# Attention turn: value products issued in two blocks instead of four, value projections of a later tile right behind the second block

### What does this kernel compute?

```python
def _L0_attn_ref(x, Wqkv, bqkv, Wo, bo):
    B, S, D = x.shape
    H = HEADS
    hd = D // H
    qkv = x @ Wqkv.T + bqkv
    qkv = qkv.reshape(B, H, S, 3 * hd)
    q, k, v = jnp.split(qkv, 3, axis=-1)
    scores = jnp.einsum('bhsd,bhtd->bhst', q, k) * (1.0 / math.sqrt(hd))
    attn = jax.nn.softmax(scores, axis=-1)
    vals = jnp.einsum('bhst,bhtd->bhsd', attn, v)
    vals = vals.reshape(B, S, D)
    return vals @ Wo.T + bo
...
x = x + 0.5 * _L0_ffn_ref(_layernorm(x, axis=-1), L0_ffn_W_gate, L0_ffn_We_gate, L0_ffn_We_in, L0_ffn_We_out)
x = x + _L0_attn_ref(_layernorm(x, axis=-1), L0_attn_Wqkv, L0_attn_bqkv, L0_attn_Wo, L0_attn_bo)
x = x + 0.5 * _L0_ffn_ref(_layernorm(x, axis=-1), L0_ffn_W_gate, L0_ffn_We_gate, L0_ffn_We_in, L0_ffn_We_out)
```

### Which lines change?

In a turn the two value groups of tile c - 1, which stood in slices 0 and 1, both stand in slice 1, and the value projections of tile c + 3, which stood in slice 2, follow on them. The two groups of tile c, which stood in slices 5 and 7, both stand in slice 6. The matmuls themselves, their operands and the waits ahead of them are the same. The warm-up matmuls of the first turns stay in slice 2.

```diff
@@ -1480,12 +1480,13 @@
                         keep_warm(pe, 1)
                     if k == 0 and ok(c + 1):
                         max_t(it, c + 1)
-                    if k < 2 and ok(c - 1):
-                        values(it, c - 1, 1, k)
-                    if k == 2 and ok(c + 3):
+                    if k == 1 and ok(c - 1):
+                        values(it, c - 1, 1, 0)
+                        values(it, c - 1, 1, 1)
+                    if k == 1 and ok(c + 3):
                         v(it, c + 3)
-                        if ramp and not ok(c + 2):
-                            keep_warm(pe, 12)
+                    if ramp and k == 2 and ok(c + 3) and not ok(c + 2):
+                        keep_warm(pe, 12)
                     if k == 3 and ok(c - 2):
                         project(it, c - 2)
                     if it is None and c == TILES - 1:
@@ -1501,8 +1502,9 @@
                             logits(pe, 1, 2)
                     if it is None and c == TILES and k == 4:
                         ranks(pe, 1, 0, EARLY)
-                    if k in (5, 7) and ok(c):
-                        values(it, c, 0, (5, 7).index(k))
+                    if k == 6 and ok(c):
+                        values(it, c, 0, 0)
+                        values(it, c, 0, 1)
                     if k == 5 and ok(c + 4):
                         x_t(it, c + 4)
             for_turns(pe, turn)
```

### Where does the old version spend its time?

One profiled execution on the slowest core, in us unless ns is written; L12 is line 12 of the kernel. 1 busy time (PEld: TensorE's weight loads), 2 busy tenths in 40 slices (PEclk: granted clock), 3 DMA queues, 4 the chain that ended last, 5 costly groups with the idle time before them and its releaser, 6 DMA issues.

```text
span 642.3 us, 13170 instructions
## 1 busy us (share of the span) xinstructions
PE 559.3 (87%) x3612; PEld 386.9 (60%) x3613; DVE 445.9 (69%) x1037; ACT 366.9 (57%) x691; POOL 278.5 (43%) x621
## 2 busy tenths in 40 slices
PE   5977999999988999999999999998621999999960
PEld 5736888989755544455544445443411788888850
DVE  6694666666427788888888888885576466566636
ACT  3664555555300288888888888779400555555530
POOL 5026888888421111222332222111112588888830
PEclk9677999999998999999999999999955799999995
DMA  9532111111024344444444444411210111111106
GB/s 287 177 114 95 46 46 45 45 42 48 31 50 120 79 100 112 112 106 105 108 122 127 114 103 102 101 30 28 75 40 5 34 42 45 45 44 45 45 31 191
DMA packets 107897, 52.00 MB, mean 81 GB/s; under 512 B 72976, under 2 KB 94864, under 8 KB 107856
## 3 DMA queue, kind: packets, MB, share of 16 engines
q1 hardware_dynamic: 102736, 41.00, 24.7%
q0 software_dynamic: 5120, 10.50, 5.2%
HBM read 30.89 MB, written 20.58 MB: 80 GB/s over the span
## 4 chain that ended last, share of the span: by engine, by line
PE 60%; DVE 17%; issue 8%; POOL 6%; DMA 5%; ACT 3%; SPq 1%; POOLq 0%; DVEq 0%; ACTq 0%
PE MISC L1351 9%; PE S L1378 9%; PE PVB L1406 9%; DVE mx L1152 6%; PE ST L1391 5%; PE ST L1343 4%; PE S L1335 3%; PE S L1337 2%; PE ST L1337 2%; PE ST L1335 2%; PE S L1336 2%; PE ST L1336 2%; POOL big L572 2%; PE ST L1359 1%; POOL y_tok L582 1%
## 5 line engine op out<-in xcount | busy, mean ns | idle before, releaser
L1152 DVE TENSOR_REDUCE mx<-S 128x1 f32<-128x512 f32 x256 | 170.2, 682 | 34.8 <-PE S L1378 33.2
L777 ACT ACTIVATE big<-ST 128x1024 f32<-128x1024 f32 x128 | 130.4, 1021 | 28.7 <-PE ST L1391 26.9
L1378 PE MATMUL S<-stack,qz 128*128 128x512 f32 x256 | 116.0, 453 | 6.6 <-DMA stack<-qk_hop 1.7
L1092 DVE TENSOR_TENSOR big<-ST,big 128x512 f32<-128x512 f32 x80 | 55.3, 692 | 62.0 <-ACT big L749 48.1
L1351 PE MATMUL MISC<-w_exp,stack 128*128 x640 | 95.9, 292 | 2.7 <-DVE big L1101 2.7
L1378 PEld LDWEIGHTS S<-stack,qz 128*128 128x128 f32 x256 | 48.8, 191 | 74.8 <-DVE mx L1152 45.4
L572 POOL DMA_INDIRECT big<-x_tok,row_now x80 | 80.4, 1005 | 13.3 <-issue 13.3
L582 POOL DMA_INDIRECT y_tok<-big,row_now x80 | 79.7, 996 | 12.5 <-issue 10.7
L1351 PEld LDWEIGHTS MISC<-w_exp,stack 128*128 128x128 f32 x640 | 81.3, 190 | 3.5 <-issue 3.5
L1391 PE MATMUL ST<-stack,kz 128*128 128x512 f32 x256 | 81.6, 402 | 0.5 <-ACT big L777 0.3
L1095 DVE TENSOR_TENSOR stack<-ST,stack 128x512 fp32r<-128x512 f32 x80 | 55.3, 691 | 25.7 <-ACT stack L753 25.7
(11 more groups left out here) (198 smaller groups left out, 932.9 us busy)
## 6 DMA issues: line engine op xcount, KB each, us to landing
stack<-qk_hop SPq DMA_DIRECT2D x16, 512.0 KB, 4.1
qk_hop<-qk_hl SPq DMA_DIRECT2D x96, 64.0 KB, 1.9
big<-in_w_gate_up SPq DMA_DIRECT2D x8, 512.0 KB, 3.9
att_hop<-o_sb SPq DMA_DIRECT2D x16, 256.0 KB, 4.3
qz<-qk_hop SPq DMA_DIRECT2D x64, 48.0 KB
big<-in_w_down SPq DMA_DIRECT2D x8, 256.0 KB, 4.6
yg<-y_tok SPq DMA_DIRECT2D x16, 128.0 KB, 2.2
nd<-att_hop SPq DMA_DIRECT2D x32, 64.0 KB, 2.1
```

What stands on the lines that cost most here:

```text
L777: act.activation(prob[:, cp, b, :, :].rearrange("p c s -> p (c s)"), ST[k % 2][:, :], ACT.Exp, scale=HD ** -0.5).then_inc(a_exp, 1)
L1092: dve.tensor_tensor(h_act[:, c % 2, :], up_p[c % 2], s_act[:, c % 2, :], ALU.mult).then_inc(q.h, 1)
L1152: dve.tensor_reduce(mx[:, c % 2, u:u + 1], SB[u % 2][:, :], X, ALU.max).then_inc(a_max, 1)
L1378: pe.matmul(SB[u % 2][:, :], qz[:, b, P * ch:P * (ch + 1)], k_st(r), start=True, stop=True).then_inc(a_s, 1)
```

### What were the times without the change?

| | |
|---|---|
| time, median of 3 runs | 642.88 us (642.17 to 645.05) |
| the profiled execution's own time | 644.01 us |
| span of the profile | 642.3 us |
| granted TensorE clock, mean | 0.933 |
| TensorE busy (matmuls) | 559.3 us, 87% |
| VectorE busy | 445.9 us, 69% |
| ScalarE busy | 366.9 us, 57% |
| GpSimd busy | 278.5 us, 43% |

### Faster or slower?

The edit cost 3.6% of the run time.

| | before | after |
|---|---|---|
| time, median of 4 runs each on the same chip | 643.81 us (642.17 to 645.05) | 667.02 us (664.91 to 667.66) |
| ratio, 95% interval | | 1.036 [1.032, 1.039] |
| span of the profile | 642.3 us | 665.9 us |
| TensorE busy | 559.3 us | 562.7 us |
| VectorE busy | 445.9 us | 444.0 us |

What follows compares the result with a forecast made beforehand. The prediction took TensorE and VectorE, tied by two score buffers, to bound the turn together. About 1.6 us more VectorE idling over fourteen turns, 22 us, less about 1 us for the last two, gave 663 us, range 648 to 677.

Steps and rivals of the forecast that it cites:

- VectorE's idle time: In a steady turn, VectorE's idle time was to grow from 2.0 us to between 3.4 and 4, about 1.6 us more.
- 1.4 us of idle time behind slice 6's block: Behind slice 6's two value groups, 1.98 us together, VectorE was to idle about 1.4 us, a score reaching its maximum 0.45 us after starting.
- 1.2 us behind slice 1's: Slice 1's two groups and projections take 2.4 us; two combining operations hide part, leaving VectorE idle about 1.2 us.
- fourteen turns: Turns having both scores for maxima and values, each about 1.6 us longer: 22 us in all.
- the last two turns: Turns at the end that were only to save, taking about 1 us off the 22 us loss.
- Three switches of 0.2 us: On TensorE, two value groups and the projections' separate place go: 0.6 us saved a turn at best, if TensorE alone limits.
- the length of a block: TensorE work at one place in slices 6 and 1, starving VectorE when longer than its two stored maxima, 1.32 us.
- the reciprocal of 0.94 us: VectorE work ahead of slice 1's block, said to delay the preceding score matmul, so the block can't start early.
- The rival: TensorE sets the turn throughout, VectorE has slack; 0.6 us over 16 turns saved, 633 us; chance of faster 0.11.

### Why was the prediction right, and where it was coarse?

The prediction was slower, 663 us with a range of 648 to 677; the kernel took 667.0 us, 23 us more than before (ratio 1.036 [1.032, 1.039]).

**The main cause.** TensorE and VectorE are coupled by two score buffers. In a turn they have 14.7 and 12.9 us of work, and VectorE can have only two maxima, 1.3 us of work, in store. The change gathers 1.85 us of value products in slice 6 of the turn (of eight), and 1.75 us of them and 0.4 us of projections in slice 1, and takes work out of slices whose length VectorE's maxima then set: the slices that got work grew by 3.60 us, those that lost it shrank by only 2.01 us. VectorE idles for 3.7 us a turn instead of 1.85, and the turn grows from 14.92 to 16.52 us. What shows the cause is the pair of kernels with short maxima (each row maximum over 128 of the 512 columns, 0.29 instead of 0.68 us; TensorE's and ScalarE's work untouched): 633.2 us with the old placement, 634.0 us with the new one. There the slices that lost work gave back 3.91 us for 3.42 us taken (0.6 us of it a wait for GpSimd that the new placement removes). The loss of 23 us is there only with maxima that take long enough to bind.

**The size per turn.** The forecast had VectorE's idle time grow from 2.0 us a turn to between 3.4 and 4, about 1.6 us more, and the turn longer by as much. Counted the same way, as the turn less VectorE's busy time, it is 3.73 us, 1.7 us more, and the turn is 1.60 us longer. The forecast had 1.4 us of idle time behind slice 6's block and 1.2 us behind slice 1's; measured are 1.60 and 1.45 us. The forecast counted fourteen turns of it; at 1.60 us that is 22.4 us.

**The sum.** Its parts came out otherwise than forecast, and that the total is near is in part luck. The profiled spans differ by 23.6 us. 2.2 us of that stand before the fourth tile's normalised transpose (219.19 us before, 221.38 us after), of which 2.0 us are there at the first score matmul (195.9 against 197.9 us), up to which TensorE's work has the same order in both kernels; over all eight kernels this start lies between 195.4 and 197.9 us. Over the next twelve turns, to the transpose of the last tile (398.69 and 416.31 us), the changed kernel loses 15.4 us: nothing in the first two, in which the value products begin (it is 0.4 us ahead there), and 15.9 us in the other ten. From there to the last output projection (467.1 and 492.2 us) it loses 7.5 us more. 3.7 us of them fall in one turn, in which VectorE also does the statistics of four tiles for the next layer; 1.5 us of these are halved clock, of which the last section tells. Behind the last projection the changed kernel is 1.5 us faster, in work that wasn't changed. The prediction took 1 us off for the last two turns, which wasn't seen: from the last score matmul to the last projection the kernels take 36.2 and 36.0 us. Its own terms, 642.9 and 22 less 1 us, make 664 us and not 663.

**The saving.** Three switches of 0.2 us, 0.6 us a turn, were forecast at best and only if TensorE alone set the turn. With short maxima TensorE is busy 14.30 us of a turn in the old placement and 13.90 us in the new one: 0.40 us, so the step was right in kind and 0.2 us too large. (The turns differ by 0.48 us, but each holds a wait of 0.5 to 0.6 us for another engine.) At full length of the maxima this saving is buried in the wait for them. The TensorE matmul time of the value products fell by 4.7 us over the kernel (67.8 to 63.1 us busy), and nothing of it reached the end. The Trainium skill names a mechanism for the cost of a switch, on its page TensorEngine Tiling (Array Packing), section Key Properties: a change of tiling mode drains TensorE. The trace agrees: a score matmul holds TensorE for 0.23 us in front of another full-array matmul, for 0.32 us in front of a value group (128x32 tiles) and for 0.34 us behind one.

**The step that was coarse.** The prediction put the loss down to the length of a block, over the 1.3 us that two maxima last. That gives nearly the right holes, but it isn't the whole rule. With a score matmul between the two groups of each block, so that no maximum waited behind more than one group, the turn stayed at 16.48 us and the kernel at 668.5 us; VectorE idled 3.58 us in five holes instead of 3.72 in three. (The stretches between score matmuls, 1.88 and 1.43 us, were still over 1.3 us, so it shows that dividing a block inside its slice doesn't help, and not that length has no effect.) A reading that fits all the runs, but that none shows by itself: two buffers carry little of an advance from one slice into the next, so the turn is about a sum over slices of the longer of the two engines' work, and what counts is how evenly TensorE's extra work is spread over the 16 maxima.

**The reciprocal.** The prediction said that the reciprocal of 0.94 us, ahead of the block, keeps TensorE from starting it early. The trace agrees: TensorE waits 0.23 and 0.44 us for maxima ahead of slice 1's block. That isn't needed for the loss, though: with that block, projections included, moved to slice 0, beside the reciprocal, the turn was 15.96 us, against 15.84 us with it in slice 1 (both with the other two groups in their old places).

**The two blocks.** Slice 6's alone makes the turn 0.49 us longer and the kernel 651.7 us, slice 1's alone 0.92 us and 654.7 us. They sum to 1.41 us, and the change has 1.60 us. The two share slices that give time back: slices 7 and 0 shrink by 0.60 us with the first, by 0.91 us with the second and by only 1.3 us with both.

**The rival.** It was that TensorE sets the turn throughout and the time falls to 633 us. Its premise was wrong already for the kernel before: with short maxima three of its eight slices (4 to 6) were 0.74 us shorter together, so VectorE had set their length. That the turn stayed at 14.91 us there, as against 14.92, is chiefly because TensorE then waited 0.6 us for GpSimd in slice 7. And VectorE had no slack to give: its 2 us a turn were in the form of short holes, and bunching uses up more than that.

### What carries over to other kernels?

When two engines pass work through two buffers and both are over 85% busy, spread the work that only one of them has evenly over the hand-overs; saving switches by bunching it is worth a few tenths of a microsecond a turn, and cost 1.6 us here. Judge a placement slice by slice, by which engine's work is longer there: what a slice loses comes back only where that engine set its length. To test such a coupling, shorten the partner's operation in both versions, and see whether their difference stays; look also for new waits that the shortening brings, since a turn of unchanged length need not be set by the same engine.

### What did the runs show of the hardware?

Between 205 us and the last score matmul the granted clock fell once, and only in the three kernels that have both pairs of groups in slices 1 and 6 (one profiled execution of each kernel). In the turn in which VectorE also does the statistics of four tiles for the next layer, TensorE waits 1.56 us for a maximum, then 0.44 us, and then runs its block at half the clock. TensorE's timeline in the changed kernel:

```profile
424.95 0.50 PE L1378 MATMUL S<-stack,qz 128*128 128x512 f32 x1 [1.56 <-DVE mx L1152]
425.29 0.62 PE L1391 MATMUL ST<-stack,kz 128*128 128x512 f32 x2
...
426.36 0.63 PE L1378 MATMUL S<-stack,qz 128*128 128x512 f32 x1 [0.44 <-DVE mx L1152]
426.91 3.42 PE L1406 MATMUL PVB<-big,xn_v 128*32 128x512 f32 x16
```

And the same stretch by the microsecond (columns as in the first block of the result; the eighth value is the granted clock):

```profile
424.00:425.00 1.00, 0.05 (x1) 0.05 (x1) 0.96 (x5) 0.41 (x2) 0.00 (x0) 1.00 0.79 123
...
427.00:428.00 1.00, 1.00 (x8) 0.31 (x12) 0.69 (x1) 0.94 (x2) 0.00 (x0) 0.50 0.08 15
428.00:429.00 1.00, 1.00 (x8) 0.19 (x4) 0.00 (x0) 0.00 (x0) 0.45 (x1) 0.50 0.02 4
429.00:430.00 1.00, 1.00 (x8) 0.19 (x4) 0.00 (x0) 0.00 (x0) 0.00 (x0) 0.51 0.12 10
430.00:431.00 1.00, 1.00 (x38) 0.75 (x31) 0.00 (x0) 0.00 (x0) 0.00 (x0) 1.00 0.82 219
```

The block took 3.42 us instead of 1.92 us, so this cost 1.5 us, once. The same happened in the changed kernel with short maxima (its block took 3.56 us, behind a wait of 1.16 us), and explains part of why that kernel, 3.9 us ahead of its partner at the last tile's transpose (386.23 against 390.13 us), had lost the lead by the last score matmul (421.5 against 420.1 us). The rest of that loss wasn't traced. The Trainium skill tells of this gate on its page TensorE: Matmul & The Clock Gate, section What's actually happening: the clock is cut according to how busy TensorE has been recently. The trace agrees as to the two levels, 1.00 and 0.50 of full speed, 2.4 and 1.2 GHz.
